# Frames and convolution weights with 128 rows in place of 120

## The chip, the cores and the metric

One Trainium2 chip, one program on its eight cores. The time is that of the slowest core, in microseconds of the device. Each core has TensorE (PE, with its weight loads as PEld), VectorE (DVE), ScalarE (ACT), GpSimd (POOL) and SyncE (SP). SP and ACT issue the loads of this kernel, and 16 DMA engines of the core carry them out. Nothing is exchanged between the cores.

## What is computed

The input is 32 batches of 256 frames with 23 features. The first step is the one that the change touches: five neighbouring frames are joined to 115 features, multiplied with a 115 x 128 matrix, passed through a ReLU and normalised with mean and variance over all batches and times:

```python
xc = jnp.concatenate([x[:, i:i + T_out, :] for i in range(5)], axis=-1)   # (32, 252, 115)
h = jax.nn.relu(jnp.einsum('btf,of->bto', xc, W) + b)
mean = jnp.mean(h, axis=(0, 1))
var = jnp.mean(jnp.square(h - mean), axis=(0, 1))
h = (h - mean) * jax.lax.rsqrt(var + 1e-5) * gamma + beta
```

After it come an attention layer (8 heads, low-rank queries and keys, causal mask) and a layer with eight experts, of which each token uses two. Both are added to h.

## The kernel before, in words

Each core owns four of the 32 batches. Since mean and variance go over all 32, every core computes the convolution of all 32 batches by itself; attention and experts it computes for its own four.

**Layout.** The joined features stand on the SBUF partitions. The host lays them out as an array of K_PAD = 120 rows (115 features and 5 rows of zeros) by 32 x 252 = 8064 columns of fp32, so that a row has 32256 bytes. The tile `frames` has the same shape. The weights are the first K_PAD rows of `conv_in`, an array of 128 rows by 131 columns, whose rows from 115 on are zeros already (L188).

**Loads.** SP issues eight loads of `frames` one after the other (L270), with 1, 1, 2, 2, 3, 3, 2 and 2 chunks of 504 columns (FRAME_PARTS), each with a semaphore of its own. Behind them in the same queue come `pick`, `token_pack`, `masks`, the expert weights `w1_raw` and `w2` (1 MB each), and `ffn_pack`. ACT issues `conv_in` (L423) and `pack` (L424), which holds the attention's weights. On the partitions, `frames` has 120 rows, `token_pack` and `masks` 126, `pick` 16, and `conv_in`, `pack`, `w1_raw`, `w2` and `ffn_pack` 128. The result goes out from a tile of 128 rows.

**Convolution.** PE runs over 16 chunks c0 to c15 (L1044). Ahead of c1 it runs 3 matmuls on an idle tile, ahead of c2 it runs 6 (FILL, L1037), then waits for the part that the chunk belongs to. One chunk is one fp32 matmul of 504 columns (L1049), which the trace shows as two passes. ACT applies the ReLU (L434) and DVE takes the statistics (L674). Four PSUM banks go round. The parts hold c0, c1, c2-3, c4-5, c6-8, c9-11, c12-13 and c14-15.

**What stands between.** After c5, PE waits for ten steps of POOL (`prepare`, L329 to L339), which start when DVE has summed two matrices of `pack` (L669, L670), and multiplies two small matrices (L1052, L1053); c6 is behind them on PE. After c15 come the folded matrices (L1018 to L1032), 9 matmuls on the idle tile, and the first product of the attention (L1012 in `stat`), which needs h normalised by DVE, ACT and POOL (L683 to L904).

Of the kernel before, what the change touches and what calls it, by code (L numbers as in the profile page):

```python
# [17 lines left out]
T = T_IN - (CTX - 1)  # L18
TILE = T // 2
K_IN = CTX * D_IN  # L20
K_PAD = 120
D = 128
N_TOK = B * T
CH = 2 * T
# [56 lines left out]
def build(nc, A, out):  # L81
    ctx = ExitStack()
    with ctx:
        def sb(name, shape, dt=F32, where=ctx):
            return where.enter_context(nc.sbuf_tensor(name, shape, dt))
# [75 lines left out]
        with ExitStack() as conv_mem:  # L161
            def cb(name, shape, dt=F32):
                return sb(name, shape, dt, conv_mem)
            frames = cb("frames", [K_PAD, B_ALL * T])
            relu_own = cb("relu_own", [D, N_TOK])
# [21 lines left out]
        trig, rank = K["trig"], K["rank"]  # L187
        conv_w = conv_in[0:K_PAD, 0:D]  # L188
        conv_bias, gamma, beta = (conv_in[:, D + k:D + k + 1] for k in range(3))
# [1258 lines left out]
```

## Time and profile before

| | us |
|---|---|
| median of three runs | 158.98 |
| lowest and highest run | 158.81, 159.20 |
| the profiled execution | 158.93 |
| its span, slowest core (core 3) | 157.2 |
| spans of the eight cores | 154.9 to 157.2 |

The span runs from a core's first to its last instruction; the time also has what lies around it, 1.7 us in the profiled execution. Over the span PE is busy 92%, DVE 60%, ACT 51% and POOL 24%. The page of the profile shows the DMA engines busy in the first 28 us of 157 and nearly idle after. In a timeline, "x8" is the number of instructions merged into a line, and the time is from the first one's start to the last one's end.

### The profile page before, as it was taken

Reading aid. Unit: us, or ns where it says so; the run is one execution under the profiler, and the core shown is the slowest. Engines: PE = TensorE matmul, PEld = TensorE weight load, DVE = VectorE, ACT = ScalarE, POOL = GpSimd, SP = SyncE. Lnnn points to the kernel's source line nnn. Section 1 sums busy time; section 2 is a strip of 40 time slices with the busy share of each in tenths; the row PEclk is TensorE's granted clock in tenths of the full one; section 3 lists DMA queues with packets and bytes.
Section 4 is the critical chain, followed back from the end, with each engine's and each line's share of the span. In section 5 each row is a group of like instructions: output and inputs, shape, how many; then the busy total and the mean of one; then the engine's idle time right before and its main releaser. Section 6 shows DMA issues by size and latency. Waiting matters only on the chain.

```text
span 157.2 us, 2314 instructions; the slowest of 8 cores (154.9 to 157.2 us)
## 1 busy us (share of the span) xinstructions
PE 144.6 (92%) x791; PEld 90.3 (57%) x791; DVE 94.4 (60%) x237; ACT 79.7 (51%) x172; POOL 37.2 (24%) x84
## 2 busy tenths in 40 slices
PE   6989799996799899998996999999999999999991
PEld 2332345575565757576565667887666665665440
DVE  4035568878697789597483237645746844344641
ACT  3117566527665647386356557894567543333000
POOL 7254000874646014423134610002000000000000
PEclk9999999999999999999998699999999999999999
DMA  5999999200000000000000000000000000001001
GB/s 129 227 238 239 227 224 366 101 4 6 0 0 0 1 5 0 2 4 0 2 0 2 4 0 2 4 0 0 0 2 0 4 0 0 0 0 66 0 0 66
DMA packets 2619, 7.57 MB, mean 48 GB/s; under 512 B 452, under 2 KB 1488, under 8 KB 2352
## 3 DMA queue, kind: packets, MB, share of 16 engines
q1 hardware_dynamic: 2320, 6.86, 16.4%
q10 hardware_dynamic: 288, 0.57, 1.4%
q8 instruction: 6, 0.10, 0.2%
q14 instruction: 5, 0.04, 0.1%
HBM read 6.88 MB, written 0.52 MB: 47 GB/s over the span
## 4 chain that ended last, share of the span: by engine, by line
PE 71%; DMA 11%; DVE 8%; issue 3%; ACT 2%; SPq 2%; DVEq 0%
PE ps L1274 17%; DMA frames<-in_frames_dram 10%; PE ps L1012 7%; PE ps L1014 6%; PE ps L1013 6%; PE ps L1037 5%; PE ps L1049 4%; PE ps L1177 3%; PE ps L1093 3%; DVE neg_max L785 3%; PE ps L1257 2%; PE ps L1126 2%; PE ps L1153 1%; PE ps L1201 1%; SPq L270 1%
## 5 line engine op out<-in xcount | busy, mean ns | idle before, releaser
L972 DVE TENSOR_TENSOR act_f<-act_f,ps 128x1008 f32<-128x1008 f32 x16 | 19.2, 1203 | 18.6 <-PE ps L1257 16.3
L1274 PE MATMUL ps<-act_f,w 128*128 128x504 f32 x64 | 29.5, 586 | 0.0
L615 ACT ACTIVATE act_f<-ps,ffn_pack 128x504 f32<-128x504 f32 x32 | 20.5, 683 | 15.1 <-PE ps L1014 15.0
L1037 PE MATMUL ps<-idle 128*128 128x512 bf16 x63 | 17.5, 418 | 2.6 <-DVE v_ones L757 1.3
L1049 PE MATMUL ps<-frames,conv_in 120*128 120x504 f32 x32 | 16.0, 635 | 2.1 <-DMA frames<-in_frames_dram 1.9
L1274 PEld LDWEIGHTS ps<-act_f,w 128*128 128x128 f32 x64 | 12.0, 189 | 9.9 <-issue 8.9
L785 DVE TENSOR_REDUCE neg_max<-ps 126x2 f32<-126x504 f32 (+1 forms) x24 | 15.2, 676 | 3.2 <-PE ps L1129 2.5
L1012 PE MATMUL ps<-xh,w_hi 128*128 128x504 f32 x32 | 16.2, 507 | 0.0
L509 ACT ACTIVATE p<-ps 126x504 f32<-126x504 f32 x24 | 12.7, 585 | 3.3 <-PE ps L1150 2.4
L674 DVE BATCH_NORM_STATS2 bn<-relu_other 128x6 f32<-128x504 f32 x14 | 9.6, 683 | 7.0 <-ACT relu_other L434 7.0
L434 ACT ACTIVATE relu_other<-ps,conv_in 128x504 f32<-128x504 f32 x14 | 9.5, 679 | 7.0 <-PE ps L1049 7.0
L1037 PEld LDWEIGHTS ps<-idle 128*128 128x128 bf16 x63 | 6.3, 107 | 10.9 <-issue 3.7
L1014 PE MATMUL ps<-xh,w_lo 128*128 128x504 f32 x32 | 12.5, 390 | 0.0
L1013 PE MATMUL ps<-xl,w_hi 128*128 128x504 f32 x32 | 12.5, 389 | 0.0
L1049 PEld LDWEIGHTS ps<-frames,conv_in 120*128 120x128 f32 x32 | 5.7, 196 | 10.4 <-DMA frames<-in_frames_dram 5.9
L1093 PE MATMUL ps<-eye_r,slots 126*128 126x126 f32 x64 | 8.7, 279 | 1.0 <-issue 0.9
L375 POOL TENSOR_SCALAR_AFFINE_SELECT p<-p 126x504 f32<-126x504 f32 (+1 forms) x12 | 9.2, 769 | 0.0
L1093 PEld LDWEIGHTS ps<-eye_r,slots 126*128 126x128 f32 x64 | 7.8, 191 | 2.1 <-issue 1.9
L1257 PE MATMUL ps<-comb_t,pick 128*128 128x504 f32 x16 | 7.9, 493 | 0.0
L1012 PEld LDWEIGHTS ps<-xh,w_hi 128*128 128x128 f32 x32 | 6.0, 189 | 2.8 <-issue 2.1
L1013 PEld LDWEIGHTS ps<-xl,w_hi 128*128 128x128 f32 x32 | 6.0, 189 | 2.6 <-issue 1.9
L373 POOL TENSOR_TENSOR held<-held 1x1 f32<-1x1 f32 x12 | 2.2, 183 | 22.5 <-ACT p L509 21.8
(221 smaller groups left out, 247.2 us busy)
## 6 DMA issues: line engine op xcount, KB each, us to landing
frames<-in_frames_dram SPq DMA_DIRECT2D x4, 472.5 KB, 14.2
frames<-in_frames_dram SPq DMA_DIRECT2D x2, 708.8 KB, 14.9
w_raw<-in_we_dram SPq DMA_DIRECT2D x1, 1024.0 KB, 19.6
w<-in_we_dram SPq DMA_DIRECT2D x1, 1024.0 KB, 21.5
pack<-in_pack_dram ACTq DMA_DIRECT2D x1, 493.0 KB, 7.5
frames<-in_frames_dram SPq DMA_DIRECT2D x2, 236.2 KB, 4.9
out_dram<-total SPq DMA_DIRECT2D x1, 252.0 KB, 2.1
out_dram<-total SPq DMA_DIRECT2D x2, 126.0 KB, 1.8
```

The lines of the kernel that those rows point to most:

```text
L509: act.activation(dst, src, ACT.Exp, scale=SCALE).then_inc(s_exp, 1)
L615: act.activation(act_f[p][:, half, :], bank(UP + 2 * (n % 2) + half, D, CH), ACT.Gelu, bias=be1[:, 2 * e + half:2 * e + half + 1]).then_in ...
L785: V.tensor_reduce(dst, src, AX.X, ALU.max, negate=True).then_inc(s_max, 1)
L972: V.tensor_tensor(act_f[p][:, :, :], act_f[p][:, :, :], share, ALU.mult).then_inc(s_weighed, 1)
L1012: mm(dst, w_hi, x_hi, start=first, stop=False)
L1013: mm(dst, w_hi, x_lo, start=False, stop=False)
L1014: return mm(dst, w_lo, x_hi, start=False, stop=last)
L1037: mm(bank(k, 128, 512), idle[:, 0:128], idle[:, :], start=True, stop=True)
L1049: mm(bank(c % 4, D, CH), conv_w, chunk(frames, c), start=True, stop=True).then_inc(s_conv, 1)
L1093: last = mm(bank(stack_bank(b, k) + t, D, TILE, j * TILE), src, eye_r[:, :], start=True, stop=True)
L1257: mm(bank(spread_bank(n), D, CH), pick[:, e, :], comb_t[c][:, :], start=True, stop=True).then_inc(s_bc, 1)
L1274: last = mm(bank(DOWN[c], D, CH), w2[:, cols], act_f[n % ACTS][:, half, :], start=False, stop=e == EXPERTS - 1 and half == 1)
```

## The change

One constant: the number of rows of `frames`, of the array that it is loaded from, and of the part of `conv_in` that the matmul reads.

```diff
 K_IN = CTX * D_IN
-K_PAD = 120
+K_PAD = 128
 D = 128
```

What follows from it: the host pads the joined features with 13 rows of zeros in place of 5. Each of the eight loads of `frames` moves 128 rows of the same length, 4.13 MB in all against 3.87 MB. The 32 passes of the convolution contract 128 rows. No instruction is added, removed or moved, and no other tile changes its shape or place.

## Rows read from the trace of the kernel before

**Rows 1.** Spans and granted TensorE clock of the cores.

```profile
core 0: 156.9 us, clock 1.000
...
core 3: 157.2 us, clock 0.989
...
core 5: 156.5 us, clock 1.000
...
core 7: 156.5 us, clock 0.989
```

**Rows 2.** The chain that ended last, to 50 us: start us, us, what.

```profile
3.27 16.20 DMA frames<-in_frames_dram
19.52 6.25 PE ps L1049 x14
...
29.59 1.96 PE ps L1037 x9
31.64 0.36 PE ps L1012
```

**Rows 3.** Engines and DMA by stretch; the last columns are DMA share and GB/s.

```profile
8.00:12.00 4.00, 3.34 (x11) 1.26 (x10) 1.54 (x4) 0.82 (x2) 2.21 (x8) 1.00 1.05 249
...
16.00:20.00 4.00, 3.29 (x7) 1.35 (x8) 2.39 (x7) 2.04 (x3) 0.00 (x0) 1.00 1.04 234
...
24.00:28.00 4.00, 4.00 (x19) 2.49 (x17) 3.38 (x8) 2.40 (x4) 0.47 (x2) 1.00 0.94 385
...
142.50:143.00 0.50, 0.50 (x3) 0.38 (x2) 0.00 (x0) 0.50 (x2) 0.00 (x0) 1.00 0.96 375
```

**Rows 4.** Timeline of core 3 up to c6: start us, us, engine, line, what.

```profile
8.59 1.46 PE L1037 MATMUL ps<-idle 128*128 128x512 bf16 x6
8.75 0.22 DVE L669 TENSOR_REDUCE vecs<-pack 128x1 f32<-128x64 f32 x1 [6.08 <-DMA pack<-in_pack_dram]
10.71 4.06 PE L1049 MATMUL ps<-frames,conv_in 120*128 120x504 f32 x8 [0.66 <-DMA frames<-in_frames_dram]
13.00 0.93 POOL L339 TENSOR_SCALAR wk_g<-pack 85x256 f32<-85x256 f32 x1
13.42 0.69 DVE L674 BATCH_NORM_STATS2 bn<-relu_other 128x6 f32<-128x504 f32 x1 [0.16 <-ACT relu_other L434]
14.70 0.43 PE L1052 MATMUL ps<-pack 128*64 128x128 f32 x2
```

**Rows 5.** Timeline of core 5, same stretch.

```profile
9.82 0.22 DVE L669 TENSOR_REDUCE vecs<-pack 128x1 f32<-128x64 f32 x1 [7.15 <-DMA pack<-in_pack_dram]
14.07 0.93 POOL L339 TENSOR_SCALAR wk_g<-pack 85x256 f32<-85x256 f32 x1
```

**Rows 6.** Timeline of core 7, same stretch.

```profile
8.64 1.11 PE L1049 MATMUL ps<-frames,conv_in 120*128 120x504 f32 x2 [1.25 <-DMA frames<-in_frames_dram]
9.59 1.46 PE L1037 MATMUL ps<-idle 128*128 128x512 bf16 x6
13.88 0.93 POOL L339 TENSOR_SCALAR wk_g<-pack 85x256 f32<-85x256 f32 x1
```

**Rows 7.** Timeline of core 0: an idle PE ahead of c2.

```profile
11.55 1.96 PE L1049 MATMUL ps<-frames,conv_in 120*128 120x504 f32 x4 [2.33 <-DMA frames<-in_frames_dram]
```

**Rows 8.** Convolution passes of core 5: count, ns, first and last start.

```profile
L1049 PE MATMUL ps<-frames,conv_in x32: 586/586/1174, 4.6 to 25.6; 120*128 120x504 f32 x32
```

**Rows 9.** Convolution passes of core 7, the same view.

```profile
L1049 PE MATMUL ps<-frames,conv_in x32: 586/586/1206, 4.9 to 24.6; 120*128 120x504 f32 x32
```

**Rows 10.** Core 3 by stretch around a fall of the clock (column before DMA share).

```profile
84.00:85.00 1.00, 0.00 (x0) 0.00 (x0) 0.42 (x1) 1.00 (x2) 0.19 (x1) 1.00 0.03 8
...
88.00:89.00 1.00, 1.00 (x18) 0.39 (x8) 0.41 (x1) 0.06 (x1) 0.97 (x1) 0.50 0.00 0
```

**Rows 11.** The page: fp32 matmuls over 128 rows and 504 columns.

```profile
L1274 PE MATMUL ps<-act_f,w 128*128 128x504 f32 x64 | 29.5, 586 | 0.0
```

**Rows 12.** Core 6 at the end of the frames' loads, columns as in the third group.

```profile
21.50:22.00 0.50, 0.50 (x3) 0.27 (x2) 0.34 (x2) 0.44 (x1) 0.00 (x0) 1.00 1.03 227
```

## Prediction

> **What bounds the kernel now.** I read the spans of the cores first: 154.9 to 157.2 us, core 3 the slowest [rows 1]. Then the chain that ended last: up to 19.52 us it is one entry, the load of `frames`, and behind it seven convolution chunks on PE without a gap, then the folded matrices, nine idle matmuls and the first product of the attention at 31.64 [rows 2]. So the first 19.5 us are set by DMA and nearly all after by work on the engines. Third, the stretches: while `frames` comes in, the DMA share is full and the rate 234 to 249 GB/s; from 24 to 28 us, when only the expert weights move, the share is 0.94 and the rate 385 [rows 3]. The reader should hold on to that pair, as the forecast rests on it. Fourth, the timeline up to c6, to see what is late once the frames are not [rows 4]: PE waits for frames ahead of c2, and POOL's last preparing step ends at 13.93, shortly before PE comes to L1052.
>
> **What the change costs on the engines.** A pass contracts 128 rows in place of 120. Passes with 120 rows have a median of 586 ns [rows 8]; the expert layer's passes over 128 rows and as many columns have a mean of 586 ns [rows 11]. That edit costs nothing. ACT, DVE and POOL work on the outputs, whose shape stays.
>
> **What it costs in bytes.** 8/120 more, 6.7% of 3.87 MB, so 0.26 MB. At 234 GB/s that is 1.1 us over the whole load; at 385 it is 0.7.
>
> **What it may change in the rate.** Divide the rate by the share. While `frames` (120 rows) is loaded: 249/1.05 = 237 and 234/1.04 = 225 GB/s. In the expert weights (128 rows, 8 KB each): 385/0.94 = 410. The reason could be the length of a row, since a load of two chunks of `frames` has rows of 4032 bytes. But the first store of the result has rows of 2016 bytes on 128 rows of the tile, and reaches 375/0.96 = 391 [rows 3]. Short rows are thus not what makes `frames` slow. What is left is the number of rows on the SBUF side (120 against 128), or the step of 32256 bytes between rows on the memory side. I take the first, for what speaks against rival (c) below: rate up by 391/237 = 1.65, bytes by 1.067, so each load of the bulk takes 0.65 of its time now. The bounds of this term are 1.067 of the time now (nothing but bytes) and 0.57 (410/225 for the rate, a factor of 1.82, which with the bytes leaves 0.59, rounded down for the later parts).
>
> The Trainium skill, SBUF — State Buffer, Door 1: The DMA port swizzle, says that partitions share 16 write ports by bits of their number, eight partitions to a port; and DMA: Bandwidth & Descriptors, The descriptor swizzle, that a load of 128 partitions is dealt out so that each DMA engine has a port for itself. If loads of 120 rows are dealt out without regard to ports, two engines would meet on one, which fits the two rates above; no row of this case shows ports.
>
> **Where the gain ends.** Now c9 starts at 19.52, when its part lands [rows 2]. A new critical path shows up ahead of it. Two things hold c6 back. One is PE itself: in core 3 the six idle matmuls ahead of c2 start at 8.59 and take 1.46, so c2 starts at 10.05 at the earliest; passes in a row follow at (6.25 - 0.59)/13 = 0.435 us [rows 2], c2 to c5 are eight, so L1052 may run at 13.55. The other is POOL, which ends its preparation at 13.93, 5.2 us after DVE began on `pack` at 8.75 [rows 4]. In core 5 `pack` comes at 9.82 and POOL ends at 15.00 [rows 5]; in core 7 POOL ends at 14.81, and c2 can start at 9.59 + 1.46 = 11.05, which gives 14.55 [rows 6].
>
> From there PE runs through: two small products, each a pair as L1052 with 0.43 us, 0.8 in all [rows 4], then 20 passes, the last of which starts 19 x 0.435 = 8.3 later. So the last pass starts 9.1 us after L1052 may run. Does the load keep up? c9 would be wanted at 13.93 + 0.8 + 6 x 0.435 = 17.3, its part lands at 19.5 now. Counted from 5 us, the 14.5 us need only shrink to 12.3, a factor of 0.85; 0.65 gives a landing at 14.4. Even a third of the rise in rate would do, so the size of the rise hardly matters.
>
> **With `pack` landing as now**, the last pass starts: core 3 at 13.93 + 9.1 = 23.0, now 19.52 + 13 x 0.435 = 25.2, gain 2.2, span 155.0. Core 5: 15.0 + 9.1 = 24.1, now 25.6 [rows 8], gain 1.5, span 155.0. Core 7: 23.9, now 24.6 [rows 9], gain 0.7, span 155.8. **With `pack` and the second part early**, PE's own floor decides: core 3 at 13.55 + 9.1 = 22.65, core 5 alike, spans of 154.65 and 153.5.
>
> **The clock in this sum.** From the start of the last pass to the end of the span, core 5 takes 156.5 - 25.6 = 130.9, but core 7 156.5 - 24.6 = 131.9, and core 3 132.0. Cores 3 and 7 are the ones with a granted clock of 0.989 [rows 1]: PE is idle from 84 to 85 and the clock is at 1.2 GHz by 88 [rows 10]. Such a fall costs 1.1 us. Which cores it hits after a shift by 2 us I can't tell, so it may be the slowest or none: slowest spans of 153.5 (no fall, `pack` early) to 155.8 (core 7, fall, `pack` as now). I take 154.6, near the middle, because `pack` shares DMA engines with `frames` in its time and should gain some tenths, and because two cores in eight had a fall. The 1.7 us around the span stay: **156.3 us**, 1.7% under the median of 158.98 (the profiled execution, 158.93, is 0.05 under it).
>
> **What moves earlier with it.** The expert weights land earlier by about as much as the frames are done earlier. POOL waits for them and splits two pieces, then beside the convolution instead of behind it. DVE's statistics, 0.69 us, stood beside a POOL operation at 13.42 and kept their 0.69 [rows 4], within 0.87 for two passes, so I cost that at nothing; were they 30% slower (0.90), DVE would be the bound and ten chunks cost 0.3. That POOL's splits no longer lie beside DVE's small steps after c15 may save a few tenths there, but nine idle matmuls on PE end just ahead of the attention's first product [rows 2], so at most 0.1 of it counts.
>
> **Rivals.**
> (a) *The clock falls before c6.* In cores with a late `pack`, PE is idle from about 13.6 until 15.0, which it is not now. The idle second at 84 stood ahead of a fall [rows 10]. Against it: core 0 idled 2.33 us ahead of c2 [rows 7] and shows a clock of 1.000 [rows 1]. A fall of some 3 us would here lie in passes that are the bound, and cost half its length, 1.5 us, in the slowest core: 157.8 us.
> (b) *The load is only spread wider.* If the rate per DMA engine is what limits `frames`, and 128 rows go to more engines in proportion, every engine has as much to carry as before and the parts land when they did: 158.9 us. For it: the share is full during the load. Against it: with the same full share, other transfers move 1.65 times as much [rows 3]. The Trainium skill states such a rule in DMA: Bandwidth & Descriptors, Why a DMA increments its semaphore by 16 and not by 1: the number of engines is the largest up to 16 that divides the rows, so 15 for 120 and 16 for 128, eight rows for each in either case. By that rule alone the time stays at 158.9.
> (c) *The memory side sets the rate.* If the step of 32256 bytes between rows holds `frames` to some 234 GB/s whatever the rows, the added zeros are 6.7% more at the same rate. The load is on the chain for 16.2 us [rows 2], so c9 is late by 1.1 us and everything behind it: 160.0 us, slower. It decides from the point where the rate rises by less than 6.7%. For it: no 128-row transfer in the trace has such a step. Against it, weakly: in core 6 the rate is still 227 GB/s at a share of 1.03 between 21.5 and 22 us [rows 12], where the frames are nearly through and `token_pack` and `masks` follow in the queue; these have 126 rows on the SBUF side too, but lie in memory row after row.
>
> **How the numbers follow.** Forecast 0.68 (156.3, own range 155.0 to 157.5), (a) 0.12 (157.8), (b) 0.10 (158.9), (c) 0.10 (160.0). The range runs from 155.0 (the floor of 153.5 + 1.7, less 0.2) to 158.3, which takes in (a) and leaves out (b) and (c). A measurement of this kernel can tell about 0.3%, 0.5 us, from no change. Faster: the forecast and nearly all of (a), 0.79. Same: (b) and a remainder, 0.11. Slower: 0.10.
>
> **What would show it.** Right: rate over share near 390 GB/s between 8 and 14 us; no wait for frames on PE from c6 on; L1052 preceded by a wait for POOL's L339; the last convolution pass at 22.6 to 24.1 in all cores; the chain up to c6 through `pack`, DVE L669 and POOL. Wrong in step one: the stretches still at 240, c9 still waiting for its part. Wrong in the sum: frames early, but passes spaced at more than 0.435, or a clock under 1 between 13 and 25 us. Also wrong would be a `pack` that lands later than 9.8, since it and the wider `frames` then share engines that `pack` had partly for itself: each 1 us of it costs 1 us.

## The result, and the profile after

The changed kernel takes 157.58 us (median of 18 runs, 156.78 at the lowest) against 159.19 us of the kernel before on the same chips (18 runs). The ratio is 0.990, with a 95% interval from 0.9876 to 0.9924: faster by 1.0%, 1.6 us. Forecast were 156.3 us and a range from 155.0 to 158.3. The profiled execution took 157.0 us, 1.9 less than that of before. Both kernels have rare executions in which the cores of one die run slower as a group (175.4 us before, 176.3 and 158.6 after), and the ratio leaves these out.

The spans of all cores in the profiled execution, to be read against [rows 1]:

```profile
core 0: 155.3 us, clock 0.986
core 1: 154.3 us, clock 1.000
core 2: 154.4 us, clock 1.000
core 3: 154.1 us, clock 1.000
core 4: 153.2 us, clock 0.997
core 5: 154.1 us, clock 0.996
core 6: 153.5 us, clock 1.000
core 7: 154.3 us, clock 1.000
```

Seven of the eight are shorter than the shortest of before (154.9 us), and core 0, the slowest, has a fall of the clock in it. The chain that ended last, core 0, start and length in us, answers to [rows 2]:

```profile
1.26 7.62 DMA frames<-in_frames_dram
8.93 1.11 PE ps L1049 x2
10.04 1.29 PE ps L1037 x6
11.34 3.38 PE ps L1049 x8
14.71 0.36 PE ps L1052 x2
15.08 0.38 PE ps L1053 x2
15.46 8.45 PE ps L1049 x20
...
27.81 3.30 PE ps L1037 x8
```

The load holds the chain for 7.6 us in place of 16.2, and to the end of its second part only. From 8.93 on PE runs without a wait: c1, the idle matmuls, c2 to c5, the two products of `pack`, then c6 to c15 in one row of 20 passes. The stretches of the same core, columns as in [rows 3]:

```profile
5.00:8.00 3.00, 1.37 (x5) 0.29 (x3) 0.00 (x0) 0.68 (x1) 0.00 (x0) 1.00 0.90 208
8.00:12.00 4.00, 3.07 (x10) 1.46 (x11) 1.65 (x4) 0.68 (x1) 1.73 (x6) 1.00 1.01 310
12.00:16.00 4.00, 4.00 (x13) 1.81 (x12) 2.30 (x4) 3.18 (x6) 2.21 (x5) 1.00 1.00 342
16.00:20.00 4.00, 4.00 (x11) 1.76 (x10) 3.23 (x8) 3.00 (x5) 0.00 (x0) 1.00 1.03 291
22.00:24.00 2.00, 2.00 (x8) 1.01 (x7) 1.55 (x3) 1.51 (x4) 0.00 (x0) 1.00 0.96 381
```

At the same full share the frames now come in with 291 to 342 GB/s between 8 and 20 us. That holds for all eight cores, whose mean is 313; in the kernel before they had 221 to 281, on average 244. That is the change's effect in one line. It isn't the 410 of the expert weights, and between 5 and 8 us it is no gain at all (208 here; 219 on average over the cores, 220 before). Two rows of the timeline show what that does. The first is core 0's c1, the second core 2's L1052:

```profile
8.93 1.11 PE L1049 MATMUL ps<-frames,conv_in 128*128 128x504 f32 x2 [2.56 <-DMA frames<-in_frames_dram]
```

```profile
14.83 0.43 PE L1052 MATMUL ps<-pack 128*64 128x128 f32 x2 [0.18 <-POOL wk_g L339]
```

c1 starts at 8.93 after 2.56 us of idle PE; in core 3 before, the six idle matmuls behind c1 had begun at 8.59 already [rows 4]. Over the cores c1 starts at 7.5 to 9.1, and started at 6.8 to 8.6 before. POOL's preparation and PE's own way meet within a few tenths at L1052, so both hold c6 about equally: core 2 is the only one in which PE stands still for POOL.

### The profile page after: what moved, and what is told of

Read it like the earlier page. It is cut to its first block, busy times and chain, and to the rows that moved or that the text cites. A ratio compares the mean times of both kernels' runs of the same rounds, so it can differ in the third digit from the quotient of the medians.

```text
span 155.3 us, 2310 instructions; the slowest of 8 cores (153.2 to 155.3 us)
## 1 busy us (share of the span) xinstructions
PE 141.8 (91%) x787; PEld 90.2 (58%) x791; DVE 94.0 (61%) x237; ACT 79.6 (51%) x172; POOL 37.2 (24%) x84
## 3 DMA queue, kind: packets, MB, share of 16 engines
q1 hardware_dynamic: 2392, 7.12, 14.9%
## 4 chain that ended last, share of the span: by engine, by line
PE 77%; DVE 10%; DMA 5%; issue 3%; ACT 2%; POOL 1%; DVEq 0%; SPq 0%
PE ps L1274 17%; PE ps L1049 8%; PE ps L1012 7%; PE ps L1037 7%; PE ps L1013 6%; PE ps L1014 6%; DMA frames<-in_frames_dram 5%; PE ps L1093 3%; DVE neg_max L785 3%; PE ps L1257 2%; PE ps L1177 2%; PE ps L1126 2%; PE ps L1201 1%; PE ps L1210 1%; PE ps L1129 1%
## 5 line engine op out<-in xcount | busy, mean ns | idle before, releaser
L1049 PE MATMUL ps<-frames,conv_in 128*128 128x504 f32 x32 | 14.4, 592 | 2.6 <-DMA frames<-in_frames_dram 2.6
L1012 PE MATMUL ps<-xh,w_hi 128*128 128x504 f32 x32 | 16.2, 507 | 0.0
L1049 PEld LDWEIGHTS ps<-frames,conv_in 128*128 128x128 f32 x32 | 5.8, 190 | 9.4 <-issue 4.9
L492 ACT ACTIVATE stack<-ps 128x504 fp32r<-128x504 f32 x8 | 4.7, 592 | 5.3 <-PE ps L1093 5.3
```

The source lines that it names most:

```text
L1012: mm(dst, w_hi, x_hi, start=first, stop=False)
L1049: mm(bank(c % 4, D, CH), conv_w, chunk(frames, c), start=True, stop=True).then_inc(s_conv, 1)
```

## The experiments

All ratios are against the kernel before, which ran beside each on the same chip. The edits are shown against the changed kernel, but those of experiments 1 and 8 against the kernel before.

**1. 120 rows, each part contiguous in memory.** Rival (c) by itself.

```diff
-                sp.dma_start(frames[:, cols], A["frames"][:, cols]).then_inc(s_part_in, 16)
+                sp.dma_start(frames[:, cols], A[f"frames{k}"]).then_inc(s_part_in, 16)
```

(The host lays out eight arrays in place of one.)

> 120 rows as before, but each of the eight parts of the frames is an array of its own in memory, so that its rows lie one after another (step of 2016, 4032 or 6048 bytes in place of 32256). Theory (the number of rows on the SBUF side sets the rate): nothing changes, rate over share between 8 and 20 us stays at 225 to 237 GB/s, c9 waits for its part until 19 to 20 us, the time is within 0.5 us of the kernel before. Rival (c) of the prediction (the step in memory sets the rate): rate over share rises towards 390 GB/s, no wait for frames behind c6, and the time falls by about 1.6 us as with the change.

158.88 us, ratio 0.9967 (0.9931 to 1.0003). The stretches of its core 0:

```profile
8.00:12.00 4.00, 3.59 (x11) 1.16 (x9) 1.81 (x5) 1.52 (x3) 2.98 (x9) 1.00 0.97 255
12.00:16.00 4.00, 3.29 (x10) 1.45 (x11) 2.45 (x4) 2.34 (x5) 0.96 (x2) 1.00 1.02 242
16.00:20.00 4.00, 3.69 (x10) 1.48 (x9) 2.38 (x6) 2.36 (x4) 0.00 (x0) 1.00 1.00 244
```

The rate stays at 242 to 255 GB/s in this core, and over all cores at 228 to 279 (mean 248, against 244 in the kernel before). The step in memory is not what holds 120 rows back between 8 and 20 us; rival (c) is refuted as the cause. The step isn't without any effect, though: between 5 and 8 us the cores now have 246 GB/s on average in place of 220, and c1 starts at 6.4 to 7.9 us in place of 6.8 to 8.6. In the time this can't be told.

**2. 112 rows.** Is it enough that the rows divide evenly over 16?

```diff
-K_PAD = 128
+K_PAD = 112
```

(and the host leaves out the last three of the 115 features)

> Frames and weights with 112 rows: the last three of the 115 features are left out of the convolution, so its result is not the reference's. 6.7% fewer bytes than with 120 rows. If the DMA engines are merely dealt the rows in equal shares and a fuller set of engines helps (112 divides by 16, as 128 does), rate over share between 8 and 14 us is near 340 to 390 GB/s. If only the full 128 rows are dealt out without two engines in each other's way, it stays at 225 to 240 GB/s and c9 waits for its part until 18 to 19 us. [...]

157.36 us in its one execution, with 6.7% fewer bytes than with 120 rows. Core 7, its slowest, and then the same core of the kernel before:

```profile
8.00:12.00 4.00, 3.24 (x10) 1.37 (x11) 1.64 (x4) 0.68 (x1) 1.69 (x5) 1.00 1.03 273
12.00:16.00 4.00, 4.00 (x12) 1.58 (x11) 2.14 (x4) 3.19 (x6) 2.25 (x6) 1.00 1.02 260
16.00:20.00 4.00, 4.00 (x11) 1.67 (x10) 2.98 (x7) 2.72 (x4) 0.00 (x0) 1.00 1.04 248
```

```profile
8.00:12.00 4.00, 3.36 (x11) 1.41 (x12) 1.55 (x4) 0.68 (x1) 1.55 (x5) 1.00 1.05 281
12.00:16.00 4.00, 3.67 (x11) 1.24 (x9) 2.06 (x3) 3.01 (x6) 2.40 (x6) 1.00 0.99 256
16.00:20.00 4.00, 3.71 (x9) 1.59 (x10) 2.54 (x7) 2.22 (x4) 0.00 (x0) 1.00 1.03 260
```

Rate over share is 265, 255 and 238 with 112 rows, and 268, 259 and 252 with 120. Over all cores the rate is 255 GB/s on average, against 244 with 120 rows and 313 with 128. So the rate is that of the second case: rows that divide by 16 don't give the high one. But c9 doesn't wait for its part, as that case had it: c6 to c15 run as one row in all cores, with at most some tenths of waiting. 6.7% fewer bytes at nearly the low rate were enough to take the load off PE's way, which shows how narrowly 120 rows missed it. The time can't be put beside the others', as it is one execution and carries fewer bytes.

**3. 128 rows in two transfers of 64.** Does the tile have to have 128 rows, or each transfer?

```diff
-                sp.dma_start(frames[:, cols], A["frames"][:, cols]).then_inc(s_part_in, 16)
+                for half in range(2):
+                    rows = slice(64 * half, 64 * half + 64)
+                    sp.dma_start(frames[rows, cols], A["frames"][rows, cols]).then_inc(s_part_in, 16)
```

(and PE waits for 32 in place of 16)

> 128 rows, but each part is loaded by two transfers, rows 0 to 63 and rows 64 to 127, one behind the other in the same queue. Bytes, rows and steps are those of the change. If it is enough that the whole tile has 128 rows, rate over share stays at 300 to 340 GB/s between 8 and 16 us. If each single transfer must cover all 128 partitions for the DMA engines to be out of each other's way, it falls to 220 to 260 GB/s and c9 waits for its part to 18 us or later.

161.31 us in one execution. Core 5, the slowest, and then core 0:

```profile
8.00:12.00 4.00, 3.20 (x6) 1.39 (x7) 0.73 (x3) 0.68 (x1) 2.47 (x9) 0.51 1.05 243
12.00:16.00 4.00, 4.00 (x11) 1.49 (x10) 1.01 (x2) 0.68 (x1) 1.47 (x2) 0.64 1.03 229
16.00:20.00 4.00, 4.00 (x13) 1.76 (x12) 2.06 (x3) 3.10 (x6) 0.00 (x0) 1.00 1.02 225
```

```profile
8.00:12.00 4.00, 3.63 (x7) 1.53 (x8) 0.77 (x2) 0.68 (x1) 3.04 (x10) 0.62 1.05 295
```

The same bytes to the same places, and in six of the eight cores the rate is back at 225 to 265 GB/s. In cores 0 and 4 it is 244 to 295, in part as high as that of one transfer. The mean over all cores is 247, against 313 for single transfers over all 128 partitions. Why two cores differ is open. The time says less: c0 too is late here (7.5 to 8.8 us, against 4.6 to 4.9), and behind this wait the clock is at 1.2 GHz for some microseconds in five of the cores. That c0 is late because its two halves are issued and drained one behind the other is likely, but not shown.

**4. 128 rows loaded, 120 contracted.**

```diff
-        conv_w = conv_in[0:K_PAD, 0:D]
+        conv_w = conv_in[0:120, 0:D]
```

(and `chunk(frames[0:120, :], c)` in L1049)

> 128 rows are loaded, but the matmul contracts only the first 120, as before. Theory (all of the change's effect is in the load, the eight more rows cost PE nothing): the same time as the changed kernel within 0.5 us, 1.6 us under the kernel before, and passes of 586 ns. Rival (contracting 128 rows costs PE something, in duration or in the clock that is granted): faster than the changed kernel by up to 1 us, with fewer falls of the clock.

Ratio 0.992 (0.9883 to 0.9957), inside which lies the changed kernel's 0.990. The median of 158.63 us is 1.05 above the changed kernel's, though, where 0.5 was expected at most: six of its eight executions behind the ratio take 158.1 to 158.8 us, but four of 16 with the change. The rival is refuted, as leaving out the eight rows makes nothing faster; that both take the same time within 0.5 us is not shown. The passes of this run, and those of the changed kernel:

```profile
L1049 PE MATMUL ps<-frames,conv_in x32: 584/586/1048, 4.7 to 25.2; 120*128 120x504 f32 x32
```

```profile
L1049 PE MATMUL ps<-frames,conv_in x32: 586/586/690, 4.6 to 23.3; 128*128 128x504 f32 x32
```

Medians of 586 ns with either: the eight rows cost PE nothing, and the effect is in the load. The run also showed what the prediction had in the wrong place. Its slowest core, 6, spans 157.2 us with a clock of 0.975:

```profile
7.00:8.00 1.00, 0.00 (x0) 0.00 (x0) 0.00 (x0) 0.12 (x1) 0.00 (x0) 1.00 1.03 240
8.00:9.00 1.00, 0.00 (x0) 0.00 (x0) 0.00 (x0) 0.00 (x0) 0.00 (x0) 1.00 0.97 261
9.00:10.00 1.00, 0.90 (x2) 0.45 (x3) 0.60 (x3) 0.00 (x0) 0.14 (x1) 0.71 1.06 331
10.00:11.00 1.00, 1.00 (x3) 0.15 (x1) 0.36 (x1) 0.10 (x1) 0.79 (x3) 0.50 0.94 300
11.00:12.00 1.00, 1.00 (x4) 0.36 (x3) 0.39 (x1) 0.58 (x1) 0.78 (x3) 0.50 1.18 345
```

PE stands idle from 7 to 9, waiting for c1's part, and then runs at 1.2 GHz to 12 and somewhat beyond: c2 starts at 13.03, where core 0 of the changed kernel has it at 11.17.

**5. 128 rows, each part contiguous in memory.** The edit of experiment 1 in the changed kernel.

> 128 rows and each part an array of its own in memory. With the change alone, rate over share is 307 to 347 GB/s between 8 and 16 us, under the 410 of the expert weights. If the step of 32256 bytes in memory takes the rest, the rate over share rises to about 390 and the second part lands earlier than 8.9 us, and the time falls a further 0.3 to 1 us. If it takes nothing, all is as with the change, within 0.5 us.

Ratio 0.9873 (0.9805 to 0.994), median 157.84 us. Core 2, its slowest, has 305 to 320 GB/s:

```profile
8.00:12.00 4.00, 3.92 (x12) 1.56 (x12) 1.65 (x4) 1.04 (x2) 2.26 (x8) 1.00 0.98 320
12.00:16.00 4.00, 3.94 (x13) 1.65 (x12) 2.54 (x4) 2.82 (x6) 1.68 (x3) 1.00 0.99 316
```

Over all cores the mean is 308, with 313 for the change. No rise to 390. What keeps the frames' rate under that of the expert weights isn't the step in memory either; it stays open. Two things differ from the change. Between 5 and 8 us the rate is 243 GB/s on average in place of 219, as in experiment 1; in core 0 it is 251 in place of 208:

```profile
5.00:8.00 3.00, 1.17 (x5) 0.23 (x3) 0.00 (x0) 0.68 (x1) 0.00 (x0) 1.00 0.89 251
```

c1 starts at 7.2 to 8.4 us in place of 7.5 to 9.1. And in three cores c9 waits for its part, up to 0.81 us in core 0, where it starts at 18.16: at some 310 GB/s the load has no room left there. With three executions behind the ratio the time tells nothing.

**6. The two products of `pack` behind c8.**

```diff
-FOLD = 5
+FOLD = 8
```

> The changed kernel with the two products that need POOL's preparation moved from behind c5 to behind c8 on PE. Theory A (the late first chunks hold the convolution: c1 starts at 8.5 to 9.1 in most cores when its part lands, and c2 to c5 run straight behind it until L1052, so POOL's end at 14.0 to 14.8 costs only 0 to 0.5 us): the same time as the changed kernel within 0.5 us. Theory B, the one of the prediction's sum (POOL's preparation, from the landing of pack on, holds c6): c6 starts 0.8 us or more earlier and the time falls by 1 us or more against the changed kernel.

Ratio 0.9934 (0.9896 to 0.9971): no gain over the change, as theory A had it. There is a further reason besides the late first chunks. c6 in core 2:

```profile
14.33 2.80 PE L1049 MATMUL ps<-frames,conv_in 128*128 128x504 f32 x6 [0.67 <-DMA frames<-in_frames_dram]
```

With POOL out of the way, c6 waits for its part of the frames in six of the eight cores, by 0.23 to 0.67 us, and starts at 14.3 to 14.9 where it waits. In the changed kernel c6 starts at 14.35 to 15.5. The load is still next in line, by less than a microsecond.

**7. `pack` loaded behind the part of c2 and c3.**

```diff
-            act.dma_start(pack[:, :], A["pack"]).then_inc(s_pack, 16)
```
```diff
+                if at == 2:
+                    sp.dma_start(pack[:, :], A["pack"]).then_inc(s_pack, 16)
```

(in SP's loop, behind L270; with FOLD = 8)

> The kernel of the run before this one, and pack is no longer loaded by ACT beside the first parts of the frames but by SP behind the part of c2 and c3. Theory A (pack shares the DMA engines with the first two parts, and is why c1's part lands at 8.4 to 9.1 us): c1 starts at 6.0 to 6.5, the last pass at 20.5 to 21.5 in place of 22.4 to 23.5, the time falls by 1.5 to 2.3 us against the changed kernel, to about 155.5. Theory B (c1's part is late because all 16 engines take part in it, whatever else is in flight): c1 starts after 8 us and the time is as with the change.

157.17 us, ratio 0.9877 (0.9847 to 0.9907). Its slowest core, 7 (L1050 is the convolution here, L1038 the idle matmuls):

```profile
6.42 1.11 PE L1050 MATMUL ps<-frames,conv_in 128*128 128x504 f32 x2
11.93 1.96 PE L1050 MATMUL ps<-frames,conv_in 128*128 128x504 f32 x4 [1.19 <-DMA frames<-in_frames_dram]
14.08 2.38 PE L1050 MATMUL ps<-frames,conv_in 128*128 128x504 f32 x5 [0.19 <-DMA frames<-in_frames_dram]
```

Here c1 starts at 6.42, as theory A expected, and in five of eight cores by 7.4; in the other three, where c0 is late as well (5.4), at 8.5. So `pack` beside the frames is why c1's part is late, in most cores. But the microseconds come back at c4 and c6, whose parts now have `pack` ahead of them: c6 starts at 14.08. The expected 155.5 was wrong; moving 0.5 MB within a load that is itself nearly the bound wins nothing that can be told.

**8. The same two moves with 120 rows.**

> The same two moves in the kernel before, with 120 rows. If the rate of 120 rows is what binds, an early c1 gains nothing: c9 still waits for its part until about 19 us, and the time is within 0.7 us of the kernel before. If instead pack's place was the whole matter and 128 rows only mask it, this kernel falls to about 156 us as well.

160.89 us, ratio 1.0082 (1.0035 to 1.0129): slower, and by more than either theory allowed. Core 2, the slowest, c4 and c6:

```profile
13.13 2.58 PE L1050 MATMUL ps<-frames,conv_in 120*128 120x504 f32 x4 [2.50 <-DMA frames<-in_frames_dram]
16.39 5.15 PE L1050 MATMUL ps<-frames,conv_in 120*128 120x504 f32 x6 [0.68 <-DMA frames<-in_frames_dram]
```

At the low rate `pack` pushes c4 to 13.1, and this core's clock fell behind the wait too (it is 0.50 from 15 to 21 us): the six passes take 5.15 us. The gain of 128 rows is thus not one of `pack`'s place.

**9. Four of the nine idle matmuls moved into the small products.** On top of experiment 7.

```diff
                 pe.wait_ge(s_fold_lo, 2)
+                keep_warm(4, M0)
```
```diff
-            keep_warm(WARM[5], M0)
+            keep_warm(WARM[5] - 4, M0)
```

> The kernel with pack behind, and four of the nine idle matmuls ahead of the attention's first product now stand between the first and the later of the small products that follow c15, so that PE has the same instructions in another order. With the change, several cores show a fall of the clock between 26 and 29 us, in the small products, and 1.1 us more from their last convolution pass to the end than cores without one (131.9 against 130.8 us). If the small products' light load brings the fall, it is gone in most cores, and the time falls by up to 1 us against the kernel with pack behind. If not, or if the later products are late for what waits on them, the time is the same or up to 0.8 us longer.

157.82 us, ratio 0.9902 (0.9868 to 0.9935), nothing won against 0.9877. Core 0 of this run:

```profile
28.00:29.00 1.00, 1.00 (x5) 0.55 (x5) 0.88 (x2) 0.92 (x2) 0.59 (x1) 0.62 0.00 0
```

The clock falls there as in the changed kernel, in four of the eight cores. What brings that fall is not settled.

**10. Eight idle matmuls ahead of c1.**

```diff
-FILL = {1: 3, 2: 6}
+FILL = {1: 8, 2: 6}
```

> The changed kernel with 8 idle matmuls ahead of c1 in place of 3. In its profile PE is idle 0.65 to 2.6 us ahead of c1 (no core of the kernel before over 1.3 there), and in the run with the contraction of 120 rows one core with that idle time has a fall of the clock at 9.4 us, starts c2 at 13.0 in place of 10 to 11.3 and is the slowest by 1.9 us. Theory (the longer idle time ahead of c1 brings the clock down in some executions, which is where the executions of 158.5 to 158.8 come from): no fall before 20 us in any core, no execution over 158.2, c1 still starts when its part lands, and the median falls by 0.3 to 0.8 us against the changed kernel. Rival (the clock falls there by chance or for another reason): executions over 158.4 stay as frequent, about one in three, and the median within 0.3 us.

157.09 us, ratio 0.988 (0.9853 to 0.9906). Core 0:

```profile
5.71 1.89 PE L1037 MATMUL ps<-idle 128*128 128x512 bf16 x8
9.02 1.11 PE L1049 MATMUL ps<-frames,conv_in 128*128 128x504 f32 x2 [1.42 <-DMA frames<-in_frames_dram]
```

In four of the eight cores c1 waits behind the filling anyway. In the other four it starts right behind it, at 7.9 to 8.4 us, so there the filling may hold it by some tenths. No core of the profiled execution has a fall before 20 us. Of its six executions five are at 157.0 to 157.15 and one at 158.2. Of the changed kernel's 16 behind the ratio, twelve are at 156.8 to 157.8 and four at 158.5 to 158.8; in those four the slowest core spans 156.8 to 157.1 with a clock of 0.974 to 0.978, like core 6 of experiment 4. That fits the theory, but doesn't show it. In the profiled execution of experiment 5, which took 158.5 us, the slowest core, 2, spans 156.8 with a clock of 0.978 as well, and it has two falls that are both late:

```profile
29.00:30.00 1.00, 1.00 (x4) 0.30 (x2) 1.00 (x3) 0.49 (x1) 0.52 (x2) 0.50 0.00 0
88.00:89.00 1.00, 1.00 (x12) 0.50 (x4) 0.00 (x0) 0.56 (x1) 0.92 (x3) 0.50 0.00 0
```

Two falls in one core can thus make such an execution without any fall in the convolution. Besides, six executions against 16 settle nothing, and the two intervals overlap.

**11. Filling of 8 and 3, products behind c8.**

```diff
-FILL = {1: 3, 2: 6}
+FILL = {1: 8, 2: 3}
```

(and FOLD = 8)

> As the run before, with 3 idle matmuls ahead of c2 in place of 6 and the two products behind c8. It takes 0.65 us off PE's way from c1 to c2. If PE's way from c1 on holds the changed kernel, the last pass is 0.5 us earlier and the time 0.5 us less than in the run before. If the load is the next bound right behind it (the part of c6 lands at 14.1 to 14.8 us in the changed kernel, where c6 starts at 14.4 to 15.5), c6 waits for its part and the gain is 0.2 us or less.

157.4 us, ratio 0.9891 (0.9867 to 0.9914). Core 3, the slowest, c4 and then c6:

```profile
12.50 1.96 PE L1049 MATMUL ps<-frames,conv_in 128*128 128x504 f32 x4 [0.34 <-DMA frames<-in_frames_dram]
14.70 2.80 PE L1049 MATMUL ps<-frames,conv_in 128*128 128x504 f32 x6 [0.25 <-DMA frames<-in_frames_dram]
```

c4 and c6 wait for frames. c6 is at 14.70, 0.35 earlier than in the same core of the changed kernel, but the two small products, some 0.7 us, now come behind it. The second case held: the load is right behind.

None of the versions that load 128 rows in single transfers can be told from the change by itself; experiments 7 and 10 have the lowest medians.

## Why the prediction was right, and where not

**What bounds the kernel.** Right. The load of frames held c9; raised to 128 rows it no longer does, and c6 to c15 run as one row of passes.

**The cost of the rows on PE.** Right: 586 ns with 120 and with 128 (experiment 4).

**The cause of the low rate.** Right, and now shown as far as the rows go. The choice was between the rows on the SBUF side and the step in memory. Experiment 1 takes away the step, and from 8 us on the rate doesn't change; experiment 5 does so with 128 rows, with the same outcome. Only between 5 and 8 us does the step cost something, about a tenth of the rate. Rival (b), a load that is merely spread over more engines, would have left the landings where they were; they moved. Experiments 2 and 3 narrow it further: neither 112 rows nor two transfers of 64 reach the rate of one transfer of 128 (means of 255, 247 and 313 GB/s). The Trainium skill (SBUF — State Buffer, Door 1: The DMA port swizzle) has partitions 0 to 63 on eight of the 16 ports and 64 to 127 on the other eight. The two halves of experiment 3 agree with it in direction (225 to 265 GB/s in six cores, 244 to 295 in two); the ports themselves no run here shows. Beyond the count of rows, why 120 and 112 are slow stays open.

**The size of the rise.** Missed, in the step "rate up by 391/237 = 1.65". The rate went from 249 and 234 to 310, 342 and 291 GB/s, on average 314 against 241, a factor of 1.30 (1.28 in the means over all cores). With 6.7% more bytes each load takes 0.82 of its time, not 0.65. The sentence that even a third of the rise would do is a slip: a third is a factor of 1.22, which with the bytes leaves 0.88, where 0.85 was needed. That takes a rate of 1.26 times the old one, and the measured factor is hardly more. By the prediction's own formula c9's part lands at 5 + 14.5 x 0.82 = 16.9, where it was wanted at 17.3. So the size of the rise mattered after all, and that it was just enough was luck. Experiments 6 and 11 show the same margin at c6.

**The sum from L1052 to the last pass.** Right within 0.4: in core 0 the last pass starts at 23.3, 8.7 after L1052 at 14.64; 9.1 was forecast, with the last pass at 22.6 to 24.1; over the cores it starts at 22.4 to 23.5. From there to the end of the span it takes 155.3 - 23.3 = 132.0 us in core 0, with a fall of the clock, and in core 4, without one, whose last pass starts at 22.4, 153.2 - 22.4 = 130.8: the two values of the prediction, 132.0 and 130.9.

**`pack` and the second part "should gain some tenths".** Wrong; this is the step on which the forecast came out too low. DVE begins on `pack` at 9.38 in core 0, where the prediction's cores had it between 8.75 and 9.82. c1 even starts later: 8.93 in core 0, after an idle time that no core of the kernel before had there, and at 8.5 on average over the cores in place of 7.5. Between 5 and 8 us the rate is 208 GB/s, nowhere near the later ones, and these parts carry the eight more rows. But the eight rows of the first two parts are 32 KB, by estimate 0.15 us at this rate, so most of the delay against 120 rows isn't explained by them and stays open. Experiment 7 shows that `pack`, which is loaded at the same time, is what c1's part waits behind in most cores. So PE's floor was not the 13.55 of the sum but 14.6, as bad as POOL's. Two signs that the prediction named came out otherwise by this: the chain up to c6 goes through the frames' second part and c1, not through `pack`, DVE and POOL, and only core 2 waits for L339 ahead of L1052.

**The clock.** The price of a fall late in the kernel, 1.1 us, was right, and the slowest core has one (at 28 to 31 us, not at 84). Rival (a) named a mechanism that the runs show, but at the wrong place. It put the idle time ahead of c6; where a fall came with 128 rows in single transfers, in core 6 of experiment 4, it stood ahead of c1, because c1's part was late. The price of 1.5 us is about what that core lost (c2 at 13.03 in place of 11.17). In the trace of the changed kernel no core has a fall before 20 us. Four of its 16 executions are about 1.5 us longer. That an early fall is their cause is not shown: none of the four has a trace, and experiment 5 has a core with the same span and clock and two late falls (its lines stand under experiment 10). Nor is such a fall the change's alone: in experiment 1, with 120 rows, core 6 spans 158.2 us and runs these microseconds at a mean clock of 0.58:

```profile
12.00:16.00 4.00, 4.00 (x7) 1.52 (x5) 1.37 (x2) 1.67 (x3) 2.26 (x6) 0.58 1.02 279
```

**The sum as a whole.** 2.6 us were forecast and 1.6 measured. The measured 157.58 us lies 1.3 above the forecast and just outside the forecast's own range (155.0 to 157.5); it is 0.2 from the time of rival (a), and inside the whole range only because that takes (a) in. The profiled execution gained 1.9, with a slowest span of 155.3 against the forecast 154.6. These 0.7 are the late first parts: L1052 runs at 14.64 and not at 13.55, 1.1 later, and from there to the last pass it takes 0.4 less. The fall in the slowest core is in the 132.0 us that the prediction used for core 3. The other 0.6 are between this execution and the median.

**The rivals that fell.** (b) and (c) both leave the rate over share where it was, and it rose by a factor of 1.3.

## What to carry to other kernels

Divide the rate of each load by the share of the DMA engines in the same stretch. Here two full shares with rates apart by 1.6 meant that the slower load could be made faster; how much faster they did not tell, and padding brought a factor of 1.3. In this kernel single transfers over all 128 partitions had the highest rate, and they paid off even though padding with zeros makes them 7% larger; for a load on the critical path that is worth trying. And when the transfer that sets the end is made faster, look at what lands first, not only at what lands last: here the first two parts, beside another load, gained nothing, and they set the new start of the chain.

## What the runs showed that was not expected

Two transfers of 64 rows to the two halves of a tile are in six of eight cores about as slow as one of 120 (225 to 265 GB/s against 291 to 342 for one of 128; 244 to 295 in the two other cores), though bytes and places are the same. 112 rows, which divide by 16, have nearly the rate of 120 (means of 255 and 244 GB/s). Parts that are contiguous in memory have a tenth more rate in the first microseconds (243 against 219 GB/s between 5 and 8 us with 128 rows, 246 against 220 with 120) and none later. And PE's clock fell to 1.2 GHz in core 6 of experiment 4 after some two idle microseconds ahead of c1, and not in others with as long a wait: core 0 of the changed kernel waited 2.56 us there and its clock stayed up until 28 us.
